# An attention layer's softmax sums as one block of four parts, with the self loops written into the counts

### What is the reference?

```python
loop = jnp.arange(n)
src = jnp.concatenate([edge_index[0], loop]); dst = jnp.concatenate([edge_index[1], loop])
def gat_layer(x, W, att_src, att_dst, bias, src, dst, n):
    h = (x @ W).reshape(n, H, C)
    a_src = jnp.einsum('nhc,hc->nh', h, att_src); a_dst = jnp.einsum('nhc,hc->nh', h, att_dst)
    e = jax.nn.leaky_relu(a_src[src] + a_dst[dst], 0.2)
    m = jax.ops.segment_max(e, dst, num_segments=n)
    ex = jnp.exp(e - m[dst])
    alpha = ex / jax.ops.segment_sum(ex, dst, num_segments=n)[dst]
    out = jax.ops.segment_sum(alpha[:, :, None] * h[src], dst, num_segments=n)
    return out.reshape(n, H * C) + bias
h = jax.nn.elu(gat_layer(h, W1, ...)); h = jax.nn.elu(gat_layer(h, W2, ...))
...
x = x + layer(relu(layernorm(x)))     # four times: propagation, attention, GCN, relational
```

### Which lines change?

`gat_half` is replaced by `gat_sums`, one block for a whole layer. It has four parts (destination half by pair of heads) of 50 units each; each count strip is loaded for two heads rather than four. The parts use the two halves of PSUM in turn. `steep` and `flat` of the next part are built between the units of the present one, both by TensorE with ScalarE copies. The end of a part (`keep` to `put_back`) runs between units of the next: sums are transposed to have nodes on partitions, divided by one number per node and head, biased, put through ELU, and transposed back. Self loops come with the counts, since the PSUM is refilled from a tile with the identity in place; the two places that added them go, and 1 is subtracted where the in-degrees are taken. Lines of the new function are cut only where "..." stands; blank and unchanged lines are left out.

```diff
--- before.py
+++ after.py
...
-        zeros, zeros_b = sb("zeros", [P, 2 * WIDE * P]), sb("zeros_b", [P, 512], BF16)
+        clean, zeros_b = sb("clean", [P, 2 * WIDE, 2, P]), sb("zeros_b", [P, 512], BF16)
...
+        def clean_for(q):
+            own = q // SEGS - q % SEGS * WIDE
+            first = WIDE - 1 - own if 0 <= own < WIDE else WIDE
+            return clean[:, first:first + WIDE, :, :].rearrange("p o k d -> p (o k d)")
...
-                nc.scalar.activation(full.rearrange("p o n -> p (o n)"), zeros[:, :], ACT.Copy).then_inc(freed, 1)
+                nc.scalar.activation(full.rearrange("p o n -> p (o n)"), clean_for(q + BUFS), ACT.Copy).then_inc(freed, 1)
...
+            v.tensor_copy(clean[:, WIDE - 1, 1, :], m.ident[:, :]).then_inc(cleared, 1)
+            v.tensor_copy(total[:, P:2 * P], m.ident[:, :]).then_inc(cleared, 1)
...
-                    dve.wait_ge(marked, T + 1)
-                    own = there[:, T % 2, T * P:(T + 1) * P]
-                    v.tensor_tensor(own, own, ident_b[:, :], ALU.max).then_inc(diag, 1)
...
-                step(v.tensor_copy(into[:, :], sums[:, 0:NT]))
-        for part in range(2):
-            gat_half(nc, m, part, hw, a_src, b_col, top, att_rep, hwT)
...
+                step(v.tensor_scalar(into[:, :], sums[:, 0:NT], -1.0 if first else 0.0, None, ALU.add))
+        gat_sums(nc, m, hw, a_src, b_row, top, att_rep, hwT)
+UNITS = 2 * NT
+BLOCKS = -(-HALF // P)
+def gat_sums(nc, m, hw, a_src, b_row, top, att_rep, hwT):
+    parts = [(h, g) for h in range(2) for g in range(2)]
+    last_unit = UNITS * len(parts)
+    pieces = [slice(q * PIECE, (q + 1) * PIECE) for q in range(4)]
+    acc, acc2, h_ = (r.rearrange("p t f -> p (t f)") for r in (m.acc[:, :, :], m.acc2[:, :, :], m.h[:, :, :]))
+    with phase(nc) as (sb, ps, sem, block_):
+        steep, flat = sb("steep", [P, 2, 2, HALF]), sb("flat", [P, 2, 2, HALF])
+        count = sb("count", [P, 2, HALF])
+        minus, diag = sb("minus", [P, P]), sb("diag", [P, BLOCKS, P])
+        shared = sb("shared", [P, BLOCKS, P])
+        both = shared[:, :, :].rearrange("p b n -> p (b n)")
+        y, tail = (both[:, k * BLOCKS * 2 * HC:(k + 1) * BLOCKS * 2 * HC] for k in range(2))
+        share = sb("share", [P, BLOCKS, 2])
+        z = [h_[:, 0:HALF], h_[:, HALF:], acc[:, 0:HALF], acc[:, HALF:2 * HALF]]
+        p = [acc2[:, 0:HALF], acc2[:, HALF:2 * HALF], sb("p", [P, HALF])[:, :]]
+        saved = sb("saved", [P, HALF])[:, :]
+        body = saved[:, 0:BLOCKS * 2 * HC]
+        psum = ps("sums", [P, 8, 512])
+        peaked, exped, weighed, used = (sem(n) for n in ("peaked", "exped", "weighed", "used"))
+        diag_made, lifted, laid = (sem(n) for n in ("diag_made", "lifted", "laid"))
+        kept, across, shared_out, scaled, biased, split, curved, back, put = (
+            sem(n) for n in ("kept", "across", "shared_out", "scaled", "biased", "split", "curved", "back", "put"))
+        count_in = [sem(f"count_in{k}") for k in range(2)]
+        block = block_()
...
+        @block.sync
+        def _(sp):
+            for n in range(len(parts) * NT):
+                h = parts[n // NT][0]
+                if n >= 2:
+                    sp.wait_ge(weighed, 2 * (n - 1))
+                sp.dma_start(count[:, n % 2, :], m.ac_dram[n % NT][:, 1, h * HALF:(h + 1) * HALF]).then_inc(count_in[n % 2], 16)
+        @block.scalar
+        def _(act):
+            def lay(j, r):
+                kk, kind, pair = r // 4, r % 4 // 2, r % 2
+                act.wait_ge(lifted, 8 * j + r + 1)
+                if j >= 2 and r == 0:
+                    act.wait_ge(peaked, UNITS * (j - 1))
+                for q in (2 * pair, 2 * pair + 1):
+                    into = (flat, steep)[kind][:, j % 2, kk, pieces[q]]
+                    nc.scalar.activation(into, psum[:, banks(j) + r % 2 * 2 + q % 2, 0:PIECE], ACT.Copy).then_inc(laid, 1)
+            def keep(i, qs):
+                act.wait_ge(used, UNITS * (i + 1))
+                for q in qs:
+                    nc.scalar.activation(saved[:, pieces[q]], psum[:, banks(i) + q, 0:PIECE], ACT.Copy).then_inc(kept, 1)
+            def bend(i):
+                act.wait_ge(biased, i + 1)
+                nc.scalar.activation(body, y, ACT.Relu)
+                nc.scalar.activation(tail, y, ACT.Relu, scale=-1.0).then_inc(split, 1)
+            def shrink(i):
+                act.wait_ge(split, 2 * i + 1)
+                nc.scalar.activation(tail, tail, ACT.Exp, scale=-1.0).then_inc(split, 1)
+            def put_back(i):
+                h, g = parts[i]
+                act.wait_ge(back, i + 1)
+                rows = slice(g * 2 * HC, (g + 1) * 2 * HC)
+                flat_ = psum[0:2 * HC, banks(i):banks(i) + 4, :].rearrange("p q n -> p (q n)")
+                nc.scalar.activation(m.hT[rows, h * HALF:(h + 1) * HALF], flat_[:, 0:HALF], ACT.Copy).then_inc(put, 1)
+            for r in range(8):
+                lay(0, r)
+            for n in range(last_unit):
+                i, h, t, k, kk = of_unit(n)
+                u = n % UNITS
+                act.wait_ge(peaked, n + 1)
+                nc.scalar.activation(z[n % 4], z[n % 4], ACT.Exp, bias=a_src[:, 1, t, k:k + 1]).then_inc(exped, 1)
+                if i:
+                    if u in (4, 5):
+                        keep(i - 1, (2 * u - 8, 2 * u - 7))
+                    if u == 14:
+                        bend(i - 1)
+                    if u == 15:
+                        shrink(i - 1)
+                    if u == 24:
+                        put_back(i - 1)
+                if i + 1 < len(parts) and 28 <= u < 44 and u % 2 == 0:
+                    lay(i + 1, (u - 28) // 2)
+            i = len(parts) - 1
+            keep(i, range(4))
+            bend(i)
+            shrink(i)
+            put_back(i)
+        @block.vector
+        def _(dve):
+            v = nc.vector
+            def turn(j, kk):
+                h, g = parts[j]
+                tiles = slice(h * HALF // P, h * HALF // P + BLOCKS)
+                if kk and j >= 2:
+                    dve.wait_ge(back, j - 1)
+                v.tensor_tensor((diag, shared)[kk][:, :, :], mid(m.ident[:, :], BLOCKS), bc(top[:, tiles, 2 * g + kk], P), ALU.mult).then_inc(diag_made, 1)
+            def peak(n):
+                i, h, t, k, kk = of_unit(n)
+                if n % UNITS < 2:
+                    dve.wait_ge(laid, 16 * i + 8 * (kk + 1))
+                if n >= 4:
+                    dve.wait_ge(weighed, n - 3)
+                v.scalar_tensor_tensor(z[n % 4], steep[:, i % 2, kk, :], a_src[:, 0, t, k:k + 1], flat[:, i % 2, kk, :], ALU.add, ALU.max).then_inc(peaked, 1)
+            def divide(i):
+                dve.wait_ge(across, i + 1)
+                v.reciprocal(share[:, :, :], across_view(i)[:, :, :, HC]).then_inc(shared_out, 1)
+            def scale(i):
+                dve.wait_ge(shared_out, i + 1)
+                v.tensor_tensor(by_block(y), across_view(i)[:, :, :, 0:HC], bc(share[:, :, :], HC), ALU.mult).then_inc(scaled, 1)
+            def shift(i):
+                g = parts[i][1]
+                dve.wait_ge(scaled, i + 1)
+                y2 = y.rearrange("p (b f) -> p b f", b=BLOCKS)
+                v.tensor_tensor(y2, y2, mid(b_row[:, g * 2 * HC:(g + 1) * 2 * HC], BLOCKS), ALU.add).then_inc(biased, 1)
+            def curve(i):
+                dve.wait_ge(split, 2 * i + 2)
+                v.scalar_tensor_tensor(y, tail, -1.0, body, ALU.add, ALU.add).then_inc(curved, 1)
+            v.memset(minus[:, :], -1.0)
+            turn(0, 0)
+            turn(0, 1)
+            peak(0)
+            peak(1)
+            for n in range(last_unit):
+                i, h, t, k, kk = of_unit(n)
+                u = n % UNITS
+                if n + 2 < last_unit:
+                    peak(n + 2)
+                if kk == 0:
+                    dve.wait_ge(count_in[n // 2 % 2], 16 * (n // 4 + 1))
+                dve.wait_ge(exped, n + 1)
+                if n >= 3:
+                    dve.wait_ge(used, n - 2)
+                v.scalar_tensor_tensor(p[n % 3], z[n % 4], FLOOR, count[:, n // 2 % 2, :], ALU.min, ALU.mult).then_inc(weighed, 1)
+                if i:
+                    if u == 9:
+                        divide(i - 1)
+                    if u == 10:
+                        scale(i - 1)
+                    if u == 11:
+                        shift(i - 1)
+                    if u == 16:
+                        curve(i - 1)
+                if i + 1 < len(parts):
+                    if u == 18:
+                        turn(i + 1, 0)
+                    if u == 24:
+                        turn(i + 1, 1)
+            i = len(parts) - 1
+            divide(i)
+            scale(i)
+            shift(i)
+            curve(i)
+        @block.tensor
+        def _(pe):
+            def lift(j, r):
+                h, g = parts[j]
+                kk, kind, pair = r // 4, r % 4 // 2, r % 2
```

(124 more changed lines are left out.)

### What does the profiler show before the change?

How to read it: one execution, slowest core, us unless ns; L and a number is a source line. 1 busy time by engine, 2 the same in 40 slices (tenths; PEclk the granted TensorE clock), 3 DMA queues, 4 the chain that set the end, 5 groups by cost and what they waited for, 6 DMA issues and landing times. The chain is left out here.

```text
span 7026.3 us, 70861 instructions
## 1 busy us (share of the span) xinstructions
PE 4939.2 (70%) x18760; PEld 3063.1 (44%) x18760; DVE 4836.3 (69%) x6777; ACT 1574.9 (22%) x2964; POOL 2608.6 (37%) x2433
## 2 busy tenths in 40 slices
PE   2777773278888887987868697786876886555555
PEld 1255552145555555883222287322223442434333
DVE  7699999767777776998989989898992002111112
ACT  0044441033333102223434310343431003000000
POOL 0177777788888871000000000000000000777774
PEclk9999999999999997559989965898998998555555
DMA  2000003343433212541101166110115665122221
GB/s 76 7 9 8 9 9 82 86 139 128 133 128 126 76 44 65 156 145 47 56 33 61 38 169 179 45 56 33 61 42 203 258 241 155 49 53 53 53 53 45
DMA packets 412973, 599.05 MB, mean 85 GB/s; under 512 B 85414, under 2 KB 307012, under 8 KB 402956
## 3 DMA queue, kind: packets, MB, share of 16 engines
q1 hardware_dynamic: 334882, 487.35, 21.6%
q0 software_dynamic: 77808, 107.93, 6.2%
HBM read 454.24 MB, written 140.87 MB: 85 GB/s over the span
## 5 line engine op out<-in xcount | busy, mean ns | idle before, releaser
L1034 POOL DMA_INDIRECT ring<-rel_dram,rel_col x782 | 742.9, 950 | 3549.6 <-SPq L71 3311.6
L945 PE MATMUL total<-to,from 128*128 128x256 f32 x2816 | 857.8, 420 | 226.3 <-issue 139.4
L790 POOL DMA_INDIRECT cells_dram<-rec,place x816 | 829.3, 1016 | 451.2 <-issue 243.4
L1503 PE MATMUL sums<-acc,hw 128*64 128x400 f32 x2144 | 783.0, 512 | 206.0 <-DVE acc L1481 206.0
L1068 PE MATMUL total<-ring,onehot 128*128 x1612 | 543.1, 498 | 452.4 <-DMA ring<-rel_dram,rel_col 451.4
L842 POOL DMA_INDIRECT ring<-l_dram,src_pair x600 | 752.3, 1254 | 182.8 <-issue 182.2
L1045 DVE TENSOR_SCALAR onehot<-iota,loc_pair 128x128 f32<-128x128 f32 x806 | 176.9, 284 | 815.6 <-PE total L1068 815.6
L945 PEld LDWEIGHTS total<-to,from 128*128 128x128 f32 x2816 | 465.8, 195 | 571.2 <-issue 544.9
L1068 PEld LDWEIGHTS total<-ring,onehot 128*128 128x128 f32 x1612 | 403.0, 311 | 593.1 <-issue 531.6
L1503 PEld LDWEIGHTS sums<-acc,hw 128*64 128x64 f32 x2144 | 274.5, 138 | 710.5 <-DVE acc L1481 386.4
L545 PE MATMUL node<-moved,onehot 128*128 128x75 f32 x1584 | 365.8, 426 | 221.0 <-DVE moved L419 221.0
(11 more groups left out here) (384 smaller groups left out, 8004.6 us busy)
## 6 DMA issues: line engine op xcount, KB each, us to landing
strip<-ac_dram SPq DMA_DIRECT2D x75, 1600.0 KB, 6.9
ac_dram<-stage SPq DMA_DIRECT2D x125, 640.0 KB, 3.5
count<-ac_dram SPq DMA_DIRECT2D x100, 800.0 KB, 4.3
h<-ac_dram SPq DMA_DIRECT2D x26, 1600.0 KB, 8.2
acc<-ac_dram SPq DMA_DIRECT2D x24, 1600.0 KB, 9.1
lo_row<-lo_dram SPq DMA_DIRECT2D x102, 256.0 KB, 3.5
rel_dram<-rows SPq DMA_DIRECT2D x25, 1024.0 KB, 5.4
mask_dram<-mask SPq DMA_DIRECT2D x25, 800.0 KB, 4.7
```

The source lines that it names most:

```text
L790: pool.indirect_dma_start(m.cells_dram[:, :], bass.IndirectOffsetOnAxis(ap=m.place[:, j:j + 1], axis=0), m.rec[:, j, :], None, bounds_chec ...
L945: nc.tensor.matmul(spots[:, at(spot), :].rearrange("p o n -> p (o n)"), from_[:, n % 2, u, :], to[:, n % 2, u, :, :].rearrange("p k d -> p ...
L1034: pool.indirect_dma_start(ring[:, c % SLOTS, :], None, m.rel_dram[:, :], bass.IndirectOffsetOnAxis(ap=m.rel_col[:, c:c + 1], axis=0)).then ...
L1503: last = nc.tensor.matmul(psum[base:base + 2 * HC, bank + q, 0:PIECE], hw[:, t, k, :], p[i % 3][:, piece], start=t == 0, stop=t == NT - 1)
```

### How fast was the old version?

| | us |
|---|---|
| median of three runs | 7028.41 |
| lowest, highest | 7024.19, 7030.47 |
| profiled execution, its own time | 7027.78 |
| its span in the profile | 7026.3 |
| VectorE (DVE) busy | 4836.3 (69%) |
| TensorE (PE) busy | 4939.2 (70%) |
| ScalarE (ACT) busy | 1574.9 (22%) |

### What was expected?

VectorE was taken as full in the attention units, so gains lay between them: 184 us from borders, 15 from identity additions, about 6 from the mask stage, 205 in all, giving 6824 us, range 6798 to 6856.

### Faster or slower?

The edit saved 2.9% of the run time.

The changed kernel takes 6823.21 us (median of 9 runs), the kernel before 7027.9 us beside it (10 runs). The ratio is 0.9711, with a 95% interval from 0.9701 to 0.9721: faster by 2.9%, about 205 us. One of the nine runs was slow, 7774.62 us at a granted clock of 0.62 where the others show 0.85, and is left out of the ratio. The predicted time was 6824 us.

The account below looks back on a forecast made before the run.

Parts of the forecast that it names:

- full in the 400 units: Attention units: VectorE has no rest, the multiplication by the counts idle 1.2 us over 136 instructions; the change leaves units as they are.
- the mask stage: Attention's mask stage: about 6 us of work like the identity additions in the units was to go.
- exposed start: Start of each attention layer: two diagonals (3.62 us), 32 matmuls and 16 copies of 0.504 us stay, about 18 us.
- three inner seams: Between a layer's four parts: only VectorE's own diagonals, reciprocal and three passes stay, 7 us a seam, 21 a layer.
- exposed end: End of each layer: drain 3 us, copies 2, 26 transposes 7 to 10, the rest 7, about 21 us stay.
- the border I took for all: Between attention halves before the change: 75.9 us with no unit running, four making 304 us, of which 184 go.
- additions of the identity in the units: Attention units: 48 additions were to go, 13.6 us busy, 15 with their gaps.
- The rival that did not come: Strip loads, 200 not 100: landing in 11 us, each stalls VectorE 2 us, near 7230 us; chance of slower 0.02.
- TensorE had room for the pieces between units: Attention units: ScalarE and TensorE have room for the pieces put between, scores run two units ahead, few new stalls expected.

### Why was the prediction right?

**What bounded the stage.** I took VectorE to be full in the 400 units and looked for the gain only between them. That held: in the changed kernel the multiplication by the counts waits 0.0 us, and a unit takes 3.53 us in both kernels. The gain of the rebuilt block is that VectorE no longer waits between halves, and has less work of its own there. A border between two halves was 75.9 us in which no unit ran, partly VectorE's own slow end and partly waits for TensorE and ScalarE. A border between two of the four parts now costs 6.6 us.

**Main cause, shown.** With the same four parts and the same cheap ends, but the pieces between parts not overlapped with units, the kernel took 7010.6 us in place of 6823.2: the overlap is worth 187 us in this form. With the overlap kept and the ends done along the old layout, it took 6934.1: the ends by node are worth 111 us. Together they are more than the block's gain of about 185 us; the likely reason is that four parts have more borders than two halves, so that four parts with neither would be slower than the kernel before, but that form was not run. With the cheap ends and no overlap a layer pays three inner borders of 36.9 us, a start of 25.8 and an end of 17.5, 154 us; before it paid two starts and ends of 75.9 together, 152 us. So in four parts the cheap ends alone only make up for the added borders, and the overlap brings the gain. What the cheap ends would bring in the old form of two halves, without added borders, no run shows. The self loops in the counts, put alone into the kernel before, brought 19 us; I had forecast 21 (15 in the units, 6 in the mask stage, where the trace shows 7.1).

**The terms of the sum.** Per layer, in us:

| term | forecast | layer 1 | layer 2 |
|---|---|---|---|
| exposed start | 18 | 25.8 | 24.5 |
| three inner seams | 21 | 19.9 | 19.9 |
| exposed end | 21 | 17.5 | 22.4 |

The start is from the block's first instruction to the first multiplication, less three scores: 3163.90 to 3195.09 and 4313.34 to 4343.26. The end runs from the last multiplication's end to the next block's first instruction, 3915.67 to 3933.13 and 5063.83 to 5086.24; the last stretch of it is idle on VectorE, 4.9 us in layer 1 and 9.9 in layer 2. An inner seam came out at 6.6 us in place of 7, in part because the reciprocal is of 26 numbers a partition (0.23 us) and not of the 52 that I had priced at 0.4.

That the total came within about 1 us is partly luck. What stays is 130 us in both layers together, not 120: the starts cost 14 more than forecast, and the seams and ends came out 4 cheaper. What stood there before was about 309 us, not 304, because the last half's end was longer than the border I took for all (44.1 us from the last multiplication to the next block, where layer 1's was 37.9). So the borders gave about 179 us where I had 184. The difference was made up by terms I had too low: about 16 us of additions of the identity in the units in place of 15, 7.1 in the mask stage in place of 6, and 3.2 after attention in place of none, which is no more than the same code differs by from run to run.

**The mis-sized start.** Two diagonals (3.6 us), 32 matmuls and 16 copies were to take 18 us. I had given a matmul no price; the sum leaves at most 0.45 us for one. TensorE's timeline of the changed kernel at the first layer's start, at the full clock:

```profile
3174.91 0.83 PE L1584 MATMUL sums<-diag,minus 128*128 128x400 f32 x2
3175.59 0.83 PE L1583 MATMUL sums<-hwT,att_rep 128*128 128x400 f32 x2
3176.26 0.83 PE L1584 MATMUL sums<-diag,minus 128*128 128x400 f32 x2
3176.93 0.83 PE L1583 MATMUL sums<-hwT,att_rep 128*128 128x400 f32 x2
3177.60 0.83 PE L1584 MATMUL sums<-diag,minus 128*128 128x400 f32 x2
```

Each row is "x2" and the rows follow each other by 0.67 us, and the trace holds 256 matmuls of L1583 in eight parts, 32 a part, where the program has 16: one fp32 product of 400 columns is two instructions of 0.336 us. So 32 products are 21.5 us at the full clock, and the first ones were slower still. The Trainium skill, page "FP8 and Floating Point Precision", section "TensorE Precision Notes", says true FP32 goes through the array four times; an estimate from that, 4 times 400 columns at 2.4 GHz, is 0.667 us, and the trace agrees with 0.67.

**The over-priced end.** I gave 26 transposes up to 0.402 us each, the duration of one. They run in a pipeline: 13 took 1.64 us across and 3.01 us back, 4.65 in all where I had 7 to 10. That is about what separates layer 1's end, 17.5 us, from the forecast of 21.

**The rival that did not come.** A doubled traffic of count strips could have stalled VectorE. The 200 loads landed in 4.3 us at the median as the 100 had, and no wait of the multiplication names a DMA.

**Where TensorE's room was.** I said TensorE had room for the pieces between units. The largest of them are the lifts: in each, four products build half of one head's `steep` or `flat` for the next part. These windows of the changed kernel (us; busy us and instructions of each engine; granted clock, DMA share, GB/s) cover units without lifts, and then with them:

```profile
3260.00:3270.00 10.00, 6.41 (x18) 2.35 (x19) 10.00 (x7) 3.65 (x3) 0.00 (x0) 1.00 0.31 108
...
3300.00:3310.00 10.00, 10.00 (x37) 4.34 (x34) 10.00 (x7) 5.78 (x6) 0.00 (x0) 1.00 0.25 82
3310.00:3320.00 10.00, 10.00 (x34) 4.52 (x33) 10.00 (x6) 5.16 (x5) 0.00 (x0) 1.00 0.43 136
3320.00:3330.00 10.00, 10.00 (x37) 4.43 (x36) 10.00 (x7) 5.86 (x8) 0.00 (x0) 1.00 0.32 111
3330.00:3340.00 10.00, 10.00 (x33) 4.55 (x32) 10.00 (x7) 5.14 (x5) 0.00 (x0) 1.00 0.34 95
3340.00:3350.00 10.00, 9.10 (x31) 3.45 (x30) 10.00 (x7) 5.67 (x5) 0.00 (x0) 1.00 0.43 151
```

TensorE is busy for 10.00 of 10 us in four windows running, and VectorE stays at 10.00 all the same. A unit is 8 instructions of 0.336 us, 2.69 us, and a lift is as many. One after another, two units and a lift would be 8.1 us in the 7.06 us that VectorE takes for two units, and TensorE would fall behind by 1 us a lift. It does not, as its timeline shows from one lift to the next:

```profile
3323.67 0.94 PE L1583 MATMUL sums<-hwT,att_rep 128*128 128x400 f32 x2
...
3326.56 1.89 PE L1612 MATMUL sums<-p,hw 128*64 128x400 f32 x5
3327.96 0.55 PE L1612 MATMUL sums<-acc,hw 128*64 128x400 f32 x1
3328.29 0.50 PE L1612 MATMUL sums<-p,hw 128*64 128x400 f32 x1
3328.34 0.50 PE L1612 MATMUL sums<-acc,hw 128*64 128x400 f32 x1
...
3330.79 0.94 PE L1583 MATMUL sums<-hwT,att_rep 128*128 128x400 f32 x2
```

The instructions of two units (`p` is the first, `acc` the second) run side by side: from 3327.96 on those of the second start within 0.06 us after those of the first, for four instructions. Two units that are both ready so take 4.23 us (3326.56 to 3330.79) in place of 5.38, and from lift to lift are 7.12 us. TensorE falls behind by about 0.05 us a lift, not by 1. In this stretch it was at most some 2.6 us late: the sums that start at 3340.79 are of a product that was there at 3338.23. VectorE has three buffers `p` and needs only the product of three units back, so it never waits. The two units belong to two heads, whose sums the program puts in different halves of PSUM's 128 partitions; that this is what lets them run side by side is likely, and no run tests it. So the room was real, but not the room I had reckoned with. How much of it is left was read from the trace only, and no run took a buffer away. An estimate: at the lower clock, where two instructions took 1.33 us in place of 0.67, two units would take about 8.5 us of the 7.06, and TensorE would bound the stage.

### What carries over to other kernels?

When one engine is full inside the units of work, price a change by what stands between units: take the distance from the last unit's end to the next unit's start, subtract that engine's own work, and the rest is what overlap can remove. Work on the full engine has to be made smaller, not moved; here a reciprocal moved between units still cost all of its 10.1 us, and one on transposed sums 0.23. Before putting matmuls between units, count the instructions that one product becomes (two of 0.336 us here) and add them up against the time of a unit. Then look in the trace whether products of different heads run side by side: that brought two units from 5.38 to 4.23 us here, and without it each of the eight lifts would have put TensorE 1 us further behind.

### What did the runs show that I had not expected?

VectorE's reciprocal takes 10.16 us for 1600 numbers a partition (6.35 ns each), against 1.74 us from start to start for a multiplication of the same size, nearly six times as much. The Trainium skill, page "VectorE: DVE Perf Modes", section "First, the fixed hardware budget", says the reciprocal is an iterative divide with a repeat count of 8; the ratio here is 5.8, so the direction agrees and the measurement decides the size.

In a stretch of 40 us at 100% TensorE beside 100% VectorE, VectorE had no wait. The granted clock did fall where TensorE stood still: 0.60 in the 38 us of the old end of a half, of which it was busy 3.3; 0.80 in the 17 us of the new end of a layer, busy 7.3; and 1.00 or 0.99 in the units of both kernels. The levels behind these means are 1.2 and 2.4 GHz. At the start of the first layer of the changed kernel the first rows of two instructions follow each other by 1.33 to 1.50 us, in place of 0.67: that is the lower level, after TensorE had stood idle for 16.06 us.

The 3.2 us by which the stages after attention are shorter need no cause in the change: the same code took 1733.4 us there in the changed kernel, 1734.9 with the pieces not overlapped, 1736.8 with the ends in the old layout, 1735.4 with the self loops alone, and 1736.6 in the kernel before. One thing stays open. Four parts with the overlap undone and the ends in the old layout at once were not tried, so how the two interact is known only from the runs with one of them undone.
